# Two swaps of order in the fill of a pipelined audio-tower kernel

**Profile.** The page is one execution under the profiler, slowest core; times in us unless marked ns, Lnnn a source line. Parts: engine busy times, 40 slices in busy tenths (PEclk is TensorE's granted clock), DMA queues, the critical chain, the costliest instruction groups (busy, mean ns, idle before and its releaser), DMA issues.

```text
span 102.1 us, 2055 instructions
## 1 busy us (share of the span) xinstructions
PE 91.7 (90%) x674; PEld 81.2 (79%) x674; DVE 81.9 (80%) x298; ACT 64.2 (63%) x149; POOL 44.7 (44%) x58
## 2 busy tenths in 40 slices
PE   5983998899999999999999999999999999947870
PEld 2551695799999999999999999999899964546650
DVE  4588478388879969987996999489994999799950
ACT  3504789884884878597397859968827334435540
POOL 1085438416069537916953891880725033000000
PEclk9999999999999999999999999999999999999999
DMA  2950032140051014005101100300000000003484
GB/s 51 333 148 0 0 72 76 44 112 1 0 98 50 0 45 112 0 0 114 40 3 37 37 0 0 74 6 0 3 0 0 6 0 3 0 0 102 127 229 133
DMA packets 6492, 5.25 MB, mean 51 GB/s; under 512 B 849, under 2 KB 6353, under 8 KB 6482
## 3 DMA queue, kind: packets, MB, share of 16 engines
q1 hardware_dynamic: 6064, 4.93, 18.4%
q10 hardware_dynamic: 418, 0.20, 0.7%
HBM read 2.30 MB, written 1.51 MB: 37 GB/s over the span
## 4 chain that ended last, share of the span: by engine, by line
PE 73%; DVE 14%; issue 3%; ACT 3%; DMA 3%; DVEq 0%
PE bank L440 14%; PE bank L466 10%; PE bank L309 8%; PE bank L311 8%; PE bank L310 7%; PE bank L392 6%; PE bank L341 5%; PE bank L408 4%; DVE summed L997 4%; DMA wtok<-tok_w 3%; PE bank L425 3%; PE bank L361 2%; PE bank L495 2%; DVE coarse L991 2%; PE bank L461 1%
## 5 line engine op out<-in xcount | busy, mean ns | idle before, releaser
L440 PE MATMUL bank<-kern,vv 92*128 92x92 f32 x128 | 15.5, 274 | 0.0
L662 POOL TENSOR_TENSOR pcos<-base,con 128x368 f32<-128x368 f32 x8 | 7.8, 971 | 17.1 <-ACT base L526 17.1
L440 PEld LDWEIGHTS bank<-kern,vv 92*128 92x128 f32 x128 | 14.9, 192 | 0.3 <-issue 0.2
L526 ACT ACTIVATE uT<-bank,col 128x368 f32<-128x368 f32 x16 | 8.3, 563 | 8.6 <-PE bank L311 8.5
L680 POOL TENSOR_TENSOR rr<-powin,expo 128x3 f32<-128x3 f32 x8 | 7.2, 901 | 11.4 <-DVE powin L831 11.3
L466 PE MATMUL bank<-wo,prod 128*128 128x128 f32 x96 | 12.0, 275 | 0.0
L466 PEld LDWEIGHTS bank<-wo,prod 128*128 128x128 f32 x96 | 11.8, 191 | 0.0
L572 ACT ACTIVATE xn<-bank,nmrx,rxg 128x128 f32<-128x128 f32 x24 | 9.2, 457 | 3.8 <-DVE nmrx L875 3.8
L671 POOL TENSOR_TENSOR psin<-bswp,con 128x368 f32<-128x368 f32 x8 | 7.9, 987 | 4.9 <-DMA bswp<-base 4.8
L687 POOL TENSOR_SCALAR yn<-h,rr,nmr 128x128 f32<-128x128 f32 x18 | 9.3, 527 | 1.1 <-DVE nmr L836 0.6
L700 POOL TENSOR_TENSOR rr<-powin,expo 128x6 f32<-128x6 f32 x7 | 9.2, 1320 | 1.2 <-DVE powin L899 1.2
(11 more groups left out here) (116 smaller groups left out, 231.8 us busy)
## 6 DMA issues: line engine op xcount, KB each, us to landing
xT<-patches SPq DMA_DIRECT2D x8, 184.0 KB, 2.6
bswp<-base SPq DMA_DIRECT2D x14, 92.0 KB, 2.1
out<-h SPq DMA_DIRECT2D x7, 128.0 KB, 1.9
wuv<-uv_t SPq DMA_DIRECT2D x1, 320.0 KB, 3.1
out<-h SPq DMA_DIRECT2D x1, 224.0 KB, 2.6
out<-h SPq DMA_DIRECT2D x2, 112.0 KB, 2.3
con<-consts SPq DMA_DIRECT2D x1, 156.0 KB, 3.5
wo<-o_t SPq DMA_DIRECT2D x1, 128.0 KB, 3.1
```

Source lines behind the costliest of these rows:

```text
L440: last = mm(per_batch(kv_ps[c], b), vv[g.par][:, b, c * 128:(c + 1) * 128], per_batch(kern[g.par], b), start=True, stop=True)
L526: run(to, src, ACT.Silu, **kw).then_inc(silu_done, 1)
```

**Starting point.**

| what | value |
|---|---|
| time, median of 3 runs | 104.21 us (104.15 to 104.29) |
| the profiled execution's own time | 104.14 us |
| span in its profile | 102.1 us |
| busy share of the span: PE, DVE, ACT, POOL | 90%, 80%, 63%, 44% |
| granted TensorE clock | full in all 40 slices |
| chain that ended last: PE, DVE, ACT, DMA | 73%, 14%, 3%, 3% |
| base silu of the second group, ACT | 18.19, for 0.58 us |
| normalisation (xn) of the third group, ACT | 18.98, for 1.16 us |

**Reference program.**

```
h = patches @ W + b                                  # token product
x0 = layernorm(h)
xn = x0 / max(norm(x0) * 128**-0.5, 1e-5) * ln_g
u, v, base = split(silu(xn @ uv_w.T + uv_b))         # 256, 256, 128 wide
q, k = rope(base * gamma + beta)                     # half swap, cos, sin
kernel = square(relu((q @ k.T + w_bias) / sqrt(128)))
h = h + x0 + (u * (kernel @ v)) @ o_w.T + o_b
h = h + ffn(layernorm(h))                            # one scale for the whole tensor
```

**Modification.** In step -1, ScalarE makes the residual of the second group (group 1) right behind the copy `xnTh`, ahead of the two u silus of the first group; in all other steps the residual stays behind them. In step 0, TensorE makes the token product of the fourth group (group 3) ahead of the base product of the second group; in all other steps the base product stays first.

```diff
-            def step(k):
-                g = k + 1
+            def base_product(g):
                 if g.there():
                     if g.c == 0:
                         pe.wait_ge(wuvl_ready, 1)
                     wait(pe, low_ready, g.n + 1)
                     project_features(g, 0, 2 * E)
+
+            def step(k):
+                g = k + 1
+                if k.n != 0:
+                    base_product(g)
                 if g.last():
...
                     mm(to, ones2[:, :], row2[:, R_B:R_B + D].unsqueeze(1).to_broadcast([128, NT, D]),
                        start=False, stop=True).then_inc(h_ready, 1)
+                if k.n == 0:
+                    base_product(k + 1)
                 if not k.last():
                     scores(k)
...
+            def kept_residual(g):
+
+                if g.there():
+
+                    wait(act, resid_ready, g.n + 1)
+                    for j in range(NT):
+                        last = run(h2[:, bass.ds(g.n * (NT * D) + j * D, D)], h_ps[g.par][:, j * D:(j + 1) * D],
+                                   ACT.Identity, scale=ra1[g.par][:, j:j + 1], bias=nmra[g.par][:, j:j + 1])
+                    last.then_inc(res_ready, 1)
...
                     run(xnTh[g.par][:, :], tr_ps[:, 0:T], ACT.Copy).then_inc(xnT_ready, 1)
+                if k.n == -1:
+                    kept_residual(k + 2)
                 g = k + 1
...
                 if k.n < G - 1:
                     magnitudes(k + -2)
-                g = k + 2
-                if g.there():
-
-                    wait(act, resid_ready, g.n + 1)
-                    for j in range(NT):
-                        last = run(h2[:, bass.ds(g.n * (NT * D) + j * D, D)], h_ps[g.par][:, j * D:(j + 1) * D],
-                                   ACT.Identity, scale=ra1[g.par][:, j:j + 1], bias=nmra[g.par][:, j:j + 1])
-                    last.then_inc(res_ready, 1)
+                if k.n != -1:
+                    kept_residual(k + 2)
```

**Predicted.** The bound: a wait chain through ScalarE's residual and TensorE's token product, then almost wholly TensorE. Token product from 17.25 to 18.2, plus base product 0.6 to 0.7, puts scores 0.45 earlier: 103.77 us, between 103.55 and 104.1.

**Outcome.** Run time went down by 0.63%.

The changed kernel takes 103.62 us (median of 6 runs, 103.42 to 103.72) against 104.25 us (104.15 to 104.31) of the kernel before: a ratio of 0.9937, 95% interval 0.9925 to 0.995. It is faster by 0.63 us; the interval puts the gain between 0.5 and 0.8 us. The profiled execution took 103.62 us, with a span of 101.7 us. PE is busy 92.7 us in it, 91% of the span, and the chain is split as before: PE 73%, DVE 14%, ACT 3%.

What follows compares the result with a forecast made beforehand.

Steps and rivals of the forecast that it cites:

- The residual's and the token product's new times: First group's fill: residual moved ahead ends at about 17.2, not 18.31; token product starts at about 17.25, not 18.36.
- the base product behind the token product: TensorE, ahead of the scores: the base product, formerly in the wait's shadow, now adds 0.6 to 0.7 us.
- the rest keeps up "with 0.2 to spare": Behind the scores: relu and square end near 21.5, kernel-value product wants them at 21.7, so the 0.45 gain holds.
- The way to the other side: Later base silu delays half swap and q/k rotation until second group's scores wait: about 104.6 us; slower by over 0.2%: 0.05.

**Why the prediction was right.**

It forecast 103.77 us, in a range from 103.55 to 104.1; the kernel took 103.62, against 104.25 before.

**The main cause.** The kernel became faster by 0.63 us because TensorE's fourth token product, which waits for ScalarE's residual of the second group, starts 1.17 us earlier (1.78 us behind the first u product instead of 2.95), while the base product that it overtook costs only 0.50 us behind it. That leaves 0.67 at the scores, and 0.55 of it reach the last feed-forward products. Between these scores and 90 us, the trace of the changed kernel lists only 0.2 us in which TensorE waits for another engine, so a lead won there lasts. The 0.08 us between 0.55 and 0.63 lie within the measured gain's interval of 0.5 to 0.8, and no trace shows where they come from.

**Both halves are needed.** With ScalarE's order changed alone, the kernel took 104.04 us against 104.17, and TensorE stood 1.05 us idle at the base product, which waits for the u silu that had been pushed back. With TensorE's order changed alone, it took 104.71 against 104.17: the wait for the residual grew to 1.70 us and nothing filled it. One half wins 0.13, the other loses 0.54, and both together win 0.63, because each half takes away the wait that the other makes. With one of the two u silus put back ahead of the residual, the residual started 0.67 later and the kernel took 104.29 us against 104.17, with the last feed-forward products 0.65 later than in the changed kernel: the start of the residual sets the gain, nearly one to one.

**The residual's and the token product's new times.** The prediction had the residual end at 17.2 and the token product start at 17.25 where it had been 18.36, a move of 1.11. Measured, with 0.18 taken off, because the changed kernel's profile runs that much late ahead of the change: 17.14 and 17.19, a move of 1.17. Right.

**The term that was mis-sized: the base product behind the token product.** The prediction had the base product add 0.6 to 0.7 us between the token product and the scores; it added 0.50 (from its start at 18.32 to the scores at 18.82). By the profile it lasts 0.66, until 18.98, which is what was forecast; but the scores start 0.16 ahead of that end: in the profile the last pass of a product overlaps the next piece. The prediction sized the token product by its time up to the next piece and the base product, to judge by its "from 16.91 to 17.64", from start to end.

A smaller part is the opening. In the kernel before, where the base product stood behind a wait, its first weights were loaded only when the wait had ended, at 16.87 with the product at 16.91, and the first pass took 0.41 us. Behind the token product they are loaded while the product in front (18.06 to 18.48) still runs; the weight-load timeline of the kernel after has

```profile
18.14 0.19 PEld L309 LDWEIGHTS bank<-xnTh,wuvh 128*128 128x128 f32 x1
```

and the first pass, at 18.32, took 0.33. The Trainium skill says so too: TensorE: Matmul & The Clock Gate, in its table of the engine, has the queue pull weight loads ahead of products in flight. This trace agrees, with the load 0.18 us ahead of its product. With ScalarE's order alone changed, where the base product stands behind a wait and the token product follows it, it took 0.59 from start to start (17.96 to 18.55), so the opening costs 0.09.

With the token product 0.06 earlier than forecast and the base product about 0.15 cheaper, the scores came 0.67 earlier and not 0.45.

**The step that was wrong: that the rest keeps up "with 0.2 to spare".** The prediction had the first group's square end near 21.5 and the kernel-value product, which needs it, want it at 21.7. The square ended close to that, at 21.57 (21.39 with the 0.18 taken off). But the scores came earlier than forecast, so TensorE was through its transposes earlier as well, and the square's end takes time to reach it: in the four profiles in which the product came to wait, it starts 0.14 to 0.15 us behind that end, so that most of the 0.2 was no slack. In the changed kernel the kernel-value product starts at 21.72, 0.15 us behind the square's end, against 0.31 in the kernel before (22.17, with the square ended at 21.86), where it followed the transposes in its own queue. With the square of the first group taken ahead of the relu (and its scores not cut at zero), the output product came 0.12 us earlier, which is all that had been lost between the scores and the output product; the kernel took 103.50 us against 103.67 of the changed kernel, a difference that the intervals don't separate. There was no slack here: 0.12 us went back to ScalarE. The two errors, 0.22 too little gained at the scores and 0.12 lost behind them that was not foreseen, partly cancel, and the forecast gain of 0.44 fell short of the 0.63 measured. That the time fell into the range was in part luck: the 103.50 us without the loss lie just below it.

**The way to the other side** was that a later base silu of the second group delays the half swap by DMA, and so the rotation of its q and k, until its scores wait. The base silu did come 0.65 later, as forecast (18.84 with the 0.18 taken off, instead of 18.19), but VectorE came to its last rotations at 24.79, where it had been 25.17 before; GpSimd's sine product for them, from 22.33 to 23.29, was long through, and the second group's scores started at 27.46 with no idle time before them. That wait never came.

**What to carry to other kernels.**

When two engines hand work to and fro, judge a change of order by what each engine waits for in both orders: moving a piece up on one engine is worth nothing as long as the other sits at a wait in front of the place where it is used. A piece that fills a wait is free there, and costs its length where no wait is left; count that length from its start to the start of the next piece, not to its own end (0.50 us here, not 0.66), and in rows in which it runs behind another product, not behind a wait (0.59). And once a lead is won, look again at every wait that had slack, since the engine with the lead now arrives earlier: here 0.12 of 0.67 us went into one that had not been on the chain.

**What was not expected of the hardware.**

Profiles of kernels that are the same up to the change differ ahead of it. The first u product starts at 15.41 in the profile of the kernel before, and between 15.40 and 15.68 in the six others. Between the profile before and the first one after, a first difference is that the same bias product took 0.42 us in the one and 0.67 in the other, and VectorE's statistics behind it began at 5.29 and at 5.62. TensorE's timeline of the kernel after has

```profile
4.91 0.67 PE L401 MATMUL bank<-row,ones 128*128 128x384 f32 x1
```

That isn't the whole cause: with TensorE's order alone changed, the bias product took 0.42 us and the statistics began at 5.29, as in the kernel before, and the u product still came at 15.54. The granted clock reads full in that stretch in the profiles before and after, so the rows don't show why the bias product took longer; the cause of the scatter stays open. The Trainium skill (TensorE: Matmul & The Clock Gate, "What's actually happening") says that the number of products at the lower of the clock's two levels, at a kernel's start, varies from run to run; no row here shows that it is this. For an effect of 0.6 us such a scatter of up to 0.28 matters: two profiles are compared from a common point close ahead of the change, and counted so, two profiles of the changed kernel agree to 0.01 us from the token product to the output product.
